# Shift rows straight from the transposed maxima into the packed queries, and the transposition at unit 42 instead of 38

### What is the reference?

```
q = (layernorm(x) @ Wq + bq)          # 100 queries, 16 heads of 8 columns
k, v = ctx @ Wk + bk, ctx @ Wv + bv   # 1444 keys
attn = softmax(q @ k.T * 8**-0.5)     # over the 1444 keys, for each head
x = x + tanh(g) * ((attn @ v) @ Wo + bo)
```

### What was edited?

Three edits, and what follows from them:

- SyncE no longer writes `mT` to the scratch tensor `mscr` in DRAM, waits for it and reads it back into three rows of `Qp`. It issues three transfers, one for each bfloat16 part, from 13 partitions of `mT` to one partition of `Qp`, and waits for none of them. TensorE waits for all three at the boundary, and VectorE waits for the three of the pass before ahead of overwriting `mT`.
- `T_AT` goes from 38 to 42. T now stands behind the N products 4 and 5 of unit 42, in TensorE's order and in VectorE's.
- `M_END` goes from 33 to 37. The 27 M products of a step are spread over four more units.

```diff
-M_START, M_END, T_AT, N_START = 0, 33, 38, 39
+M_START, M_END, T_AT, N_START = 0, 37, 42, 39
...
                 def shift_rows(j):
                     nb = j % 2
-                    if j >= 2:
-                        sp.wait_ge(shift_in[nb], 16 * (j // 2))
                     sp.wait_ge(m_split, j + 1)
-                    sp.dma_start(mscr[nb].rearrange("t (m p) -> m t p", p=P), mT[:]).then_inc(m_out, 16)
-                    sp.wait_ge(m_out, 16 * (j + 1))
-                    sp.dma_start(Qp[ROWS:ROWS + SH, nb, :], mscr[nb]).then_inc(shift_in[nb], 16)
+                    for t in range(SH):
+                        sp.dma_start(Qp[ROWS + t:ROWS + t + 1, nb, :], mT[:, t, :]).then_inc(shift_in[nb], 16)
...
                     if j >= 1:
-                        dve.wait_ge(m_out, 16 * j)
+                        dve.wait_ge(shift_in[(j - 1) % 2], 16 * SH * ((j - 1) // 2 + 1))
...
-                        pe.wait_ge(shift_in[nb], 16 * (j // 2 + 1))
+                        pe.wait_ge(shift_in[nb], 16 * SH * (j // 2 + 1))
```

More of the change, by code:

```diff
@@ L337, in pipeline @@
     k32, kr, ks = env["k32"], env["kr"], env["ks"]
-    kscr, qscr, mscr = env["scr"]
+    kscr, qscr = env["scr"]
     sem = env["sem"]
@@ L390, in pipeline @@
         qx_ok, q_split, q_out, qm_ok = (sem(n) for n in ("qx_ok", "q_split", "q_out", "qm_ok"))
-        m_ready, m_split, m_out = (sem(n) for n in ("m_ready", "m_split", "m_out"))
+        m_ready, m_split = (sem(n) for n in ("m_ready", "m_split"))
         scored, exped, pv_done, o_evac, heads_ok = (
@@ L1489, in build @@
                 "wdn": key_space[:, 0:E * FC * D].rearrange("p (e a d) -> p e a d", e=E, a=FC)}
-        env["scr"] = (nc.dram_tensor("kscr", (2, 3, P, NK_ROW), BF16).ap(), nc.dram_tensor("qscr", (2, PARTS, 2 * HD, MROWS), BF16).ap(),
-                      nc.dram_tensor("mscr", (2, SH, MPAD), BF16).ap())
+        env["scr"] = (nc.dram_tensor("kscr", (2, 3, P, NK_ROW), BF16).ap(), nc.dram_tensor("qscr", (2, PARTS, 2 * HD, MROWS), BF16).ap())
         keys = env["k_r"][:].rearrange("p b n -> p (b n)")
```

### What does the profiler show before the change?

How to read it: one execution, slowest core, us unless ns; L and a number is a source line. 1 busy time by engine, 2 the same in 40 slices (tenths; PEclk the granted TensorE clock), 3 DMA queues, 4 the chain that set the end, 5 groups by cost and what they waited for, 6 DMA issues and landing times. The chain is left out here.

```text
span 493.7 us, 14090 instructions; the slowest of 8 cores (486.5 to 493.7 us)
## 1 busy us (share of the span) xinstructions
PE 445.5 (90%) x5334; PEld 333.3 (68%) x5334; DVE 327.8 (66%) x977; ACT 306.3 (62%) x695; POOL 154.8 (31%) x151
## 2 busy tenths in 40 slices
PE   6798997989898989898998989899989889999996
PEld 4356765657686768676876768676666558887774
DVE  4997776778738683779558873869744315696563
ACT  3446785858646766667666864688858693473331
POOL 2906464252308060433225240703000040253410
PEclk9897997979899989999999989999989799999999
DMA  7449984570072203620182007220743900000000
GB/s 169 96 123 210 275 185 116 117 182 3 13 154 50 93 6 70 141 93 2 34 182 91 3 11 158 51 91 15 174 133 113 307 13 1 1 1 1 1 0 19
DMA packets 21539, 43.17 MB, mean 87 GB/s; under 512 B 5977, under 2 KB 9785, under 8 KB 21345
## 3 DMA queue, kind: packets, MB, share of 16 engines
q1 hardware_dynamic: 21473, 42.27, 34.5%
HBM read 32.04 MB, written 10.08 MB: 85 GB/s over the span
## 5 line engine op out<-in xcount | busy, mean ns | idle before, releaser
L734 ACT ACTIVATE probs<-scores 128x400 f32<-128x400 f32 (+1 forms) x384 | 177.9, 507 | 76.4 <-PE scores L1171 75.0
L1078 PE MATMUL slot<-k_r,Qm 128*128 128x480 f32 (+1 forms) x312 | 139.8, 485 | 6.6 <-DVE k_r L813 3.1
L1171 PE MATMUL scores<-Qp,Kp 99*128 99x200 bf16 (+1 forms) x768 | 125.7, 261 | 3.9 <-ACT probs L734 3.5
L829 DVE TENSOR_REDUCE mx<-slot 128x1 f32<-128x484 f32 x104 | 68.4, 658 | 52.6 <-PE slot L1078 52.4
L1171 PEld LDWEIGHTS scores<-Qp,Kp 99*128 99x128 bf16 (+1 forms) x768 | 60.9, 106 | 50.3 <-issue 21.4
L1185 PE MATMUL o_ps<-probs,V 128*9 128x100 f32 (+1 forms) x3072 | 88.2, 258 | 1.8 <-issue 1.8
L1185 PEld LDWEIGHTS o_ps<-probs,V 128*9 128x9 f32 (+1 forms) x3072 | 64.0, 93 | 20.8 <-issue 9.3
L1078 PEld LDWEIGHTS slot<-k_r,Qm 128*128 128x128 f32 x312 | 60.5, 204 | 18.4 <-DVE mx L833 6.8
L833 DVE CUSTOM_DVE_ANT_0 over<-slot,over 128x480 f32<-128x480 f32 x104 | 67.6, 650 | 6.9 <-PE slot L1078 6.4
L714 ACT ACTIVATE over<-slot 128x480 f32<-128x480 f32 x104 | 59.9, 576 | 11.3 <-PE slot L1078 11.1
L589 POOL TENSOR_TENSOR key_space<-key_space 128x480 f32<-128x480 f32 (+1 forms) x24 | 26.7, 1111 | 109.1 <-DVE key_space L817 109.1
(11 more groups left out here) (243 smaller groups left out, 626.3 us busy)
## 6 DMA issues: line engine op xcount, KB each, us to landing
Kp<-kscr SPq DMA_DIRECT2D x42, 361.0 KB, 7.9
kscr<-key_space SPq DMA_DIRECT2D x7, 1083.0 KB, 4.7
expert_space<-in_f_wgu SPq DMA_DIRECT2D x1, 3072.0 KB, 15.2
Qp<-qscr SPq DMA_DIRECT2D x48, 50.0 KB, 2.5
ctx<-in_ctxT SPq DMA_DIRECT2D x4, 541.5 KB, 8.9
expert_space<-in_f_w SPq DMA_DIRECT2D x1, 2048.0 KB, 15.7
Kp<-kscr SPq DMA_DIRECT2D x6, 240.0 KB, 4.9
expert_space<-in_f_wgu SPq DMA_DIRECT2D x1, 1024.0 KB, 12.9
```

The source lines that it names most:

```text
L734: nc.scalar.activation(probs[0:w, n % NP_], scores[0:w, n % NE, 0:QW], ACT.Exp).then_inc(exped, 1)
L829: now_read(nc.vector.tensor_reduce(mx[:, 0, i:i + 1], src[:, 0:CUT[1]], AX.X, ALU.max), step, kind, n)
L1078: last = nc.tensor.matmul(slot[:, 0:CUT[part + 1] - CUT[part]], rounded(Qm[:, j % 2, cols(i // NTH, P)]), rounded(k_r[:, j % 2, CUT[part]: ...
L1171: last = nc.tensor.matmul(scores[0:KW[n], unit % NE, cols(a, 2 * NQ)], Kp[0:ROWS + SH, nb, g, KS[n]:KS[n] + KW[n]], Qp[0:ROWS + SH, nb, co ...
```

### What were the times without the change?

| what | value |
|---|---|
| median of 3 runs | 494.81 us (492.8 to 495.87) |
| the profiled execution | 495.7 us |
| span of its slowest core, core 2 | 493.7 us |
| spans of the other cores | 486.5 to 491.0 us |
| TensorE busy on core 2 | 445.5 us, 90% of the span |
| VectorE, ScalarE, GpSimd busy | 66%, 62%, 31% |

### Did it help?

The edit saved 2.7% of the run time.

The changed kernel takes 481.77 us (median of 4 runs, 479.88 to 506.87), and the kernel before, run beside it, 495.25 us. The ratio is 0.973, with an interval of 0.969 to 0.977: 2.7% faster. The profiled execution took 481.16 us against 495.7, 14.5 less, where my sum says 8.9.

A forecast was written before the change was run, and what follows sets the result against it. TensorE, busy 90%, was taken as the bound, losing time at T's wait and the lower clock. 7.9 + 2.5 - 1.5 = 8.9 us less gave 485.9 on the median, rounded to 486.5 us, range 481.5 to 494.5.

The forecast's parts named there:

- my sum: Whole kernel: 7.9 us from T's wait plus 2.5 from the clock, less 1.5 at the boundaries, makes 8.9 us less.
- the forecast's first sign: Changed profile, at T: no wait of over 0.5 us for `mmax`.
- Two other signs: Changed profile: last shift transfer issued 0.7 us after the split; no TensorE idle time ahead of passes 2 to 6's first score.
- I cost it at nothing; it could be worth 0.3 us a pass either way.: M products spread to unit 37: thinner VectorE load in units 0 to 33, fuller in 34 to 37, counted as zero.
- The wait at T, 1.6 us for each of passes 2 to 5 and 1.5 for pass 1: TensorE's wait for `mmax` at T, won by moving T: 7.9 us in all, range 5.7 to 11.5.
- the backlog comes back: Rival, chance 0.24: VectorE still bounds, waits return at N 2, FT 0 and N 5, clock still falls; 493 us.
- The clock, 2.5 us, half of what there was: From T to the boundary, passes 1, 2, 3 and 5: rarer falls to the lower clock win 2.5 us, range 0 to 5.4.
- three issues of 0.32 us each: SyncE's shift transfers after the split: third starts 0.65 us after the first, rows land about 2.1 us after the split.
- The new way is one transfer shorter: Shift rows at the boundary: argument against late rows, that the direct way needs one transfer less than the old way.
- The wait at the boundary, 1.5 us: TensorE waiting for shift rows: 0.5 us in pass 1, 0.2 in each of passes 2 to 5, range 0 to 9.
- more than forecast: Rival, chance 0.09: all clock falls behind T vanish, rows on time, each pass wins 2.0 us; 482 us or less.
- Late rows: Rival, chance 0.09: TensorE waits 2.3 us for shift rows at each boundary of passes 1 to 6; about 503 us.

The follow-up runs named there:

- the idle products: Kernel before, with idle products in T's own slot ahead of T's wait (12 in step 0, 8 in steps 1 to 4): 488.16 us, 0.9894.
- the two versions above: Changed kernel with the last M product back at unit 33: 495.61 us; the same with the first FT moved from unit 40 to 42: 490.5 us.
- the places alone: Kernel before with T at 42 and last M product at 37, keeping the old two transfers through DRAM: 478.0 us, on another chip 482.95 us.

### Why was the prediction right, and where it was not?

**T's wait.** Right: it is gone from the list, as the forecast's first sign said, and VectorE's split is 1.2 us behind GpSimd's work instead of 2.3 beside it. The clock from T to the boundary is 1.00 in all windows, also as said. Two other signs did not come: the last shift transfer is issued 1.8 us after the split and not 0.7, and TensorE is idle ahead of the first score of passes 5 and 6 for 2.5 and 1.0 us, which I had named as a sign of being wrong. One reading was off without weight in the sum: the sixth of T's waits before the change, 0.4 us, is that of pass 0; pass 6 waited 0.07 us and not 0.3.

**"I cost it at nothing; it could be worth 0.3 us a pass either way."** This is the step that failed. The spread of the M products alone gives 4.3 us, T's move without it gives nothing (495.61 us), and both together give 12 to 15, so most of the gain needs both. I looked only at whether VectorE's load was the same in sum, and not at which slot users wait behind an M read: the three rows of waits shown above, 8.1 us in all, were in the list that I read. The spread does two things. It takes idle time of 1.2 us out of units 0 to 24 of each of steps 2 to 4, by the waits above. And it lets the gates go ahead of the last M read, so that GpSimd has its first quarter ready when TensorE comes to the first FT. I did see that `rw` would come earlier, and used it for the length of the split only.

**The wait at T, 1.6 us for each of passes 2 to 5 and 1.5 for pass 1.** The size was near what the two edits give together, and the reason was half of it, so part of this is luck. I counted the chain through N 2, FT 0 and N 5 and left out FT 0's other input, GpSimd's product. Without the spread that input holds TensorE for 1.3 us in each of four passes. Units 38 to 42 lose 3.1 us in each of steps 2 to 4 with the clock, of which 0.5 and 0.3 come back in units 24 to 38 and 42 to 47. In pass 1, 4.6 us went and 3.0 came back ahead of T, because VectorE is busy there without a break (71.16 to 77.87 on the profiled core) and the M products that now stand there wait for it, one of them 1.24 us. This comes with the spread: units 24 to 38 of step 0 take 14.0 us with T at 38 as well, and 11.0 with M to 33. That is the backlog that I feared, at one pass of seven. As a rival ("the backlog comes back") it gave 493 us; T's move alone measured 495.6, near to it, with the wait at another place than the rival named.

**The clock, 2.5 us, half of what there was.** Mis-sized: the idle products show 4 to 5 us for the kernel before, and behind T all of it was won. I had sized it on one core, where pass 4 kept its clock; over the eight cores it fell behind 31 of the 40 waits of passes 1 to 5. Some is lost again behind the boundary of pass 1: units 0 to 12 of step 1 take 13.5 us as a mean of the cores instead of 10.6. I had looked for the clock behind T only, and not behind the new wait that I costed myself.

**The three transfers, "three issues of 0.32 us each" and 2.1 us from split to landing.** Wrong. Each issue takes 0.80 us (0.73 to 0.91 on the profiled core), the last begins 1.8 us behind the split, and the boundaries of passes 1 and 6 open 3.7 us behind it; the old two steps need 3.4 us in pass 1 and 3.1 in pass 6 with T at the same place. "The new way is one transfer shorter" does not hold. The Trainium skill ("DMA: Bandwidth & Descriptors", section on the anatomy of one DMA) puts a fixed cost of about 2.0 us on one transfer. It says so of transfers issued by GpSimd; these are issued by SyncE. From the start of the last issue (1.77 us behind the first of them) to the opening of the boundary are 1.9 us, so its figure was nearer here than the 1.35 us that I took from the row of the DRAM write.

**The wait at the boundary, 1.5 us.** The stretches behind unit 47 grew by 4.8 us. Of this 1.6 is pass 1 (forecast 0.5), 1.6 pass 6 (0.2), 0.2 to 0.4 each of passes 2 to 4 (0.2), and 0.7 pass 5, where two cores wait 1.7 and 2.3 us longer than the others. Passes 1 and 6 have no FT behind T, so the time between T and the boundary is shorter, and the shift rows are the last to be ready. T at 41 in these two steps takes most of it away, and 6.5 us with it: about 2 at the boundaries and most of the rest in the units behind them, where less time is then spent at the lower clock.

**The sum.** In all stretches ahead of unit 47 the change wins 18.9 us where I had 10.4 (7.9 and 2.5), and it loses 4.8 at the boundaries where I had 1.5: 14.0 against 8.9. The sign held, and the range by 0.3 us; the size was off by the spread and the clock on one side and by the transfers on the other. That these errors go against each other, and so kept the result inside the range, is luck. The rival "more than forecast" named the clock, and not the spread. "Late rows" was right at passes 1 and 6 in kind, and did not decide.

**The late rows at pass 5.** On two of eight cores of the changed kernel the boundary of pass 5 opens 5.4 and 6.0 us behind the split, on none when it was run again; it also happened on nine cores of three other versions with direct transfers, and on none with the old ones. The issues are on time in all of them. The packets in the traces show what is late. The three transfers are 39 packets of 256 bytes, and the last one normally starts 3.2 to 3.3 us behind the first issue. In each of the 11 late cases a single packet of the last transfer starts only 4.0 to 4.8 us behind it, within 0.03 us of the end of a 16 KB packet of the queue that the profile calls "instruction", which took 0.9 to 1.4 us. So that one packet stands behind the instruction packet; whether the two meet depends on when the latter starts.

**What stays open.** Why an issue into one partition takes 0.80 us was not tried apart. The clock does not fall behind each wait of the same length, so how many cores fall behind the boundary of pass 1 can be counted here and not foretold: with direct transfers and M to 33 it was 4 and 5 of 8 (the two versions above), after waits as long on all cores but one. And why the slowest core gains nothing from the old transfers, while the average core gains 2.1 us, is not shown.

### What carries over to other kernels?

A step that waits hides the waits of those behind it, as T's wait hid that of the first FT for GpSimd: before moving it, list every input of the next three or four users on the same engine, and ask of each when it will be ready. When two numbers of a schedule are changed at once, run each alone, since here neither was worth over 1% and both together 2.4 to 3.0%. A fixed place for all stages is a compromise; the stage with less work behind the step (steps 0 and 5 here) wants it earlier, and that was worth 1.3%.

### What did the runs show of the hardware?

- The time to issue a transfer on SyncE differed with its shape: 0.80 us from 13 partitions into one partition of SBUF, 0.32 us from the same tile to DRAM, 0.23 us from DRAM to three partitions (medians of one core each).
- One packet of 256 bytes started 0.7 to 1.5 us late when a 16 KB packet of the instruction queue, of 0.9 to 1.4 us, came before it, in 11 of 11 cases in which the rows of pass 5 were late.
- TensorE's clock fell to its lower level behind T's waits of 1.9 to 3.0 us in 31 of 40 cases (passes 1 to 5 on eight cores) and not in the others; keeping the engine busy with idle products through these waits won 1.1% by itself, and the clock then fell behind none of them.
- The clock also fell behind the boundary of pass 1 on 15 of 16 cores of the two profiles of the changed kernel, after 1.5 to 1.7 us without work: on the profiled core the next 12 units ran at a mean of 0.75, and they took 2.9 us longer than before as a mean of the cores, twice the wait itself.
- One kernel ran at 0.970 of the kernel before on one chip and at 0.976 on another, in ratios with intervals of 0.003 to 0.004 either way (the places alone, 0.9698 and 0.9763).
